# Vision block on eight cores: the last block's down product finished tile by tile, in four PSUM banks, with the order of the work set anew

## The diff under test

In the last block (m = 3) chunks 0 to 3 are multiplied as before, each for all tiles. Chunks 4 to 7 are multiplied by four calls of `down_tile`, one per tile, each with the eight products (four chunks, high and low) of its tile, and each with its own count on the semaphore. All four wait for the split of the last chunk. The tiles of this block lie in four banks, psM and psK, one to a bank, so that a tile can be read while another is written; the first product in a bank starts it. `center_out` waits for its tile alone. The calls of all engines stand in a new order.

```diff
+        def out_tile(m, t):
+            if m < GB_ - 1:
+                return psM[t // 2][:, (t % 2) * D:(t % 2 + 1) * D]
+            return (psM + psK)[t][:, 0:D]
+
+        def tile_done(m, t):
+            return NC * m + NC - HB + t + 1 if m == GB_ - 1 else NC * m + NC
...
                 def down(m, c):
                     if c == 0:
                         need(pe, S["m_out"], 1 - m)
+                        if m == GB_ - 1:
+                            pe.wait_ge(S["h2_done"], 2 * GB_)
                         need(pe, S["ksums_ready"], 1 - m)
                         need(pe, S["u_done"], T * m)
                     pe.wait_ge(S["glo_done"], NC * m + c + 1)
                     for t in range(T):
                         for ga in (g_hi, g_lo):
-                            ins = mm(psM[t // 2][:, (t % 2) * D:(t % 2 + 1) * D], ga[:, c % HB, t * P:(t + 1) * P], w2T[:, c, :],
-                                     start=(c == 0 and t % 2 == 0 and ga is g_hi), stop=(c == NC - 1 and ga is g_lo),
+                            ins = mm(out_tile(m, t), ga[:, c % HB, t * P:(t + 1) * P], w2T[:, c, :],
+                                     start=(c == 0 and (t % 2 == 0 or m == GB_ - 1) and ga is g_hi), stop=(c == NC - 1 and ga is g_lo),
                                      skip_group_check=True)
                     ins.then_inc(S["f2_done"], 1)
+
+                def down_tile(t):
+                    pe.wait_ge(S["glo_done"], NC * GB_)
+                    parts = [(c, ga) for c in range(NC - HB, NC) for ga in (g_hi, g_lo)]
+                    for k, (c, ga) in enumerate(parts):
+                        ins = mm(out_tile(GB_ - 1, t), ga[:, c % HB, t * P:(t + 1) * P], w2T[:, c, :], start=False,
+                                 stop=(k == len(parts) - 1), skip_group_check=True)
+                    ins.then_inc(S["f2_done"], 1)
...
                 transpose_g(3, 6, "glo_done", 29)
                 down(3, 3)
-                down(3, 4)
                 transpose_g(3, 7, "glo_done", 30)
-                down(3, 5)
-                down(3, 6)
-                down(3, 7)
+                down_tile(0)
+                down_tile(1)
+                down_tile(2)
+                down_tile(3)
...
                 def center_out(m, t):
                     dve.wait_ge(S["means_done"], m + 1)
-                    dve.wait_ge(S["f2_done"], NC * m + NC)
-                    stt(g[m % 2][:, t, 0:D], g2w_bc[:], smF[:, 0, t:t + 1], psM[t // 2][:, (t % 2) * D:(t % 2 + 1) * D],
+                    dve.wait_ge(S["f2_done"], tile_done(m, t))
+                    stt(g[m % 2][:, t, 0:D], g2w_bc[:], smF[:, 0, t:t + 1], out_tile(m, t),
                         ALU.mult, ALU.add).then_inc(S["u_done"], 1)
```

The end of VectorE's list, and samples of the new order in the lists of TensorE, ScalarE and VectorE:

```diff
                 center_out(3, 0)
+                scale_out(3, 0)
                 center_out(3, 1)
+                scale_out(3, 1)
                 center_out(3, 2)
-                scale_out(3, 0)
-                scale_out(3, 1)
+                scale_out(3, 2)
                 center_out(3, 3)
-                scale_out(3, 2)
                 scale_out(3, 3)
...
                 convolve(1, 1)
+                conv_bias()
                 convolve(1, 2)
                 convolve(1, 3)
                 convolve(1, 4)
+                spread_rows(0, "consts", 0)
                 convolve(1, 5)
-                conv_bias()
-                spread_rows(0, "consts", 0)
...
+                early_gelu()
                 load_columns()
                 diagonal(0)
...
                 convolve(0, 0)
-                norm_columns()
                 convolve(0, 1)
                 convolve(0, 2)
                 convolve(0, 3)
+                split_proj_bias()
                 convolve(0, 4)
```

More of the change, by code:

```diff
@@ L680, in _ @@
                 output_product(3, 1, "num_done", 16)
+                up(2, 4)
                 transpose_g(1, 7, "glo_done", 14)
+                down(1, 4)
+                down(1, 5)
+                up(2, 5)
                 transpose_g(2, 0, "glo_done", 15)
-                up(2, 4)
-                down(1, 5)
+                down(1, 6)
                 transpose_g(2, 1, "glo_done", 16)
-                up(2, 5)
-                down(1, 6)
                 down(1, 7)
+                up(2, 6)
                 transpose_g(2, 2, "glo_done", 17)
                 transpose_g(2, 3, "glo_done", 18)
-                up(2, 6)
                 up(2, 7)
@@ L905, in _ @@
                 gelu_y(3, 0)
+                high_weights()
+                norm_z(1, 0)
+                norm_z(1, 1)
+                take_xT(0, 0)
                 gelu_y(3, 1)
-                take_xT(0, 0)
+                square_y(3, 0)
                 take_xT(0, 1)
-                norm_z(1, 0)
-                high_weights()
-                square_y(3, 0)
                 square_y(3, 1)
-                norm_z(1, 1)
                 norm_z(1, 2)
                 norm_z(1, 3)
[L916 to L920, removed]
                 norm_z(2, 0)
                 norm_z(2, 1)
+                gelu_y(4, 0)
                 norm_z(2, 2)
+                square_y(4, 0)
+                gelu_y(4, 1)
+                square_y(4, 1)
+                take_xT(1, 0)
                 take_xT(1, 1)
@@ L927, in _ @@
                 gelu_y(5, 1)
+                square_y(5, 0)
+                square_y(5, 1)
                 take_xT(2, 0)
[L929 removed]
                 take_xT(2, 1)
[L931 removed]
                 exps(0)
@@ L976, in _ @@
                 take_xT(7, 0)
+                add_magnitudes(0)
+                weigh_h(0)
+                take_xT(7, 1)
+                exps(6)
                 add_magnitudes(1)
-                take_xT(7, 1)
-                weigh_h(0)
                 weigh_h(1)
                 weigh_h(2)
-                exps(6)
+                weigh_h(3)
                 exps(7)
-                weigh_h(3)
                 weigh_h(4)
-                exps(8)
                 weigh_h(5)
@@ L989, in _ @@
                 take_mT()
+                exps(8)
                 take_qT(0, 0)
                 take_qT(0, 1)
+                weigh_h(7)
                 exps(9)
@@ L1031, in _ @@
                 high_g(0, 3)
+                gelu_g(1, 0)
+                square_g(1, 0)
+                gelu_g(1, 1)
                 high_g(0, 4)
-                gelu_g(1, 0)
-                gelu_g(1, 1)
+                square_g(1, 1)
                 high_g(0, 5)
+                gelu_g(1, 2)
                 high_g(0, 6)
-                gelu_g(1, 2)
                 gelu_g(1, 3)
-                square_g(1, 0)
                 high_g(0, 7)
-                square_g(1, 1)
                 high_g(1, 0)
+                square_g(1, 2)
                 high_g(1, 1)
-                square_g(1, 2)
                 gelu_g(1, 4)
+                square_g(1, 3)
                 take_yT(3, 0)
+                take_yT(3, 1)
                 gelu_g(1, 5)
-                square_g(1, 3)
-                square_g(1, 4)
-                take_yT(3, 1)
                 gelu_g(1, 6)
                 high_g(1, 2)
+                high_g(1, 3)
+                square_g(1, 4)
                 square_g(1, 5)
-                high_g(1, 3)
+                high_x2(2, 0)
+                high_x2(2, 1)
                 gelu_g(1, 7)
@@ L1063, in _ @@
                 gelu_g(2, 1)
+                high_g(1, 6)
+                gelu_g(2, 2)
+                gelu_g(2, 3)
                 square_g(2, 0)
                 square_g(2, 1)
-                gelu_g(2, 2)
-                high_g(1, 6)
-                gelu_g(2, 3)
                 high_g(1, 7)
+                square_g(2, 2)
                 gelu_g(2, 4)
-                high_g(2, 0)
-                square_g(2, 2)
-                high_g(2, 1)
                 square_g(2, 3)
                 gelu_g(2, 5)
+                high_g(2, 0)
+                high_g(2, 1)
+                square_g(2, 4)
+                square_g(2, 5)
                 high_g(2, 2)
@@ L1320, in _ @@
                 epsilons(2)
+                centre_values(0)
                 power_z(2)
+                epsilons(3)
+                mean_z(2)
                 weigh(3, 1)
-                centre_values(0)
-                mean_z(2)
-                centre_values(1)
-                epsilons(3)
                 weigh(4, 0)
+                power_z(3)
                 weigh(4, 1)
+                weigh(5, 0)
                 epsilons(4)
-                power_z(3)
                 mean_z(3)
-                weigh(5, 0)
+                epsilons(5)
                 power_z(4)
-                epsilons(5)
                 mean_z(4)
                 normalise(0, 0)
+                centre_values(1)
                 normalise(0, 1)
                 weigh(5, 1)
-                power_z(5)
                 normalise(1, 0)
                 normalise(1, 1)
+                power_z(5)
                 mean_z(5)
+                epsilons(6)
```

(137 more changed lines are left out.)

239 lines of the change are left out of this document (104 added, 135 removed).

## The computation

```python
# tokens
y = depthwise_conv3x3(x) + conv_b
y = gelu(y @ proj_w.T + proj_b)
h = y * rsqrt(mean(y * y) + 1e-4) * norm_w
# linear attention, 16 heads
z = layernorm(h)
q, k, v = softmax(z @ Wq + bq), softmax(z @ Wk + bk), z @ Wv + bv
context = einsum("bhnd,bhne->bhde", k, v)
d_inv = 1 / (q * k.sum(tokens)).sum(-1)
h = h + ((q @ context) * d_inv + q) @ Wo + bo
# feed forward, hidden 1024, ternary weights
f = layernorm(layernorm(h)) * ln1_g + ln1_b
f = gelu(f @ ternary(w1).T + b1)
f = layernorm(f) * ln2_g + ln2_b
out = h + f @ ternary(w2).T + b2
```

## Baseline

| what | value |
|---|---|
| time, median of 3 (lowest, highest) | 226.24 us (226.1, 226.31) |
| the profiled execution, its time | 226.16 us |
| its span (slowest core) | 224.4 us |
| granted TensorE clock by core | 0.984 to 0.997 |
| busy: TensorE, VectorE, ScalarE, GpSimd | 94%, 83%, 71%, 58% of the span |
| TensorE busy, 36 to 60 us | 23.02 of 24.00 us |
| TensorE busy, 60 to 100 us | 40.00 of 40.00 us |
| TensorE busy, 100 to 140 us | 37.00 of 40.00 us |
| TensorE busy, 140 to 180 us | 39.94 of 40.00 us |
| TensorE busy, 180 to 218.8 us | 38.80 of 38.80 us |
| granted clock, 20 to 24 us, 24 to 28 us | 0.83, 0.74 |
| granted clock, all stretches from 28 to 218.8 us | 1.00 |

### One profiled run, no edit

The page is one execution under the profiler, slowest core; times in us unless marked ns, Lnnn a source line. Parts: engine busy times, 40 slices in busy tenths (PEclk is TensorE's granted clock), DMA queues, the critical chain, the costliest instruction groups (busy, mean ns, idle before and its releaser), DMA issues.

```text
span 224.4 us, 4358 instructions; the slowest of 8 cores (223.2 to 224.4 us)
## 1 busy us (share of the span) xinstructions
PE 210.3 (94%) x1450; PEld 162.1 (72%) x1450; DVE 185.3 (83%) x381; ACT 158.6 (71%) x369; POOL 130.3 (58%) x216
## 2 busy tenths in 40 slices
PE   7997979899999999999899999999999999999990
PEld 4752446688888888887667767687887777867780
DVE  0918499999979989898898897979889689978855
ACT  3866597998999893442441368997888778989940
POOL 6048898677898854730481979796850705107040
PEclk9999699999999999999999999999999999999999
DMA  6993000000000000000000000000000100020022
GB/s 153 258 377 145 3 4 0 0 0 3 0 4 0 0 3 1 0 0 3 0 0 3 1 0 3 1 0 4 0 0 32 65 3 0 1 76 22 0 96 93
DMA packets 4108, 7.61 MB, mean 34 GB/s; under 512 B 499, under 2 KB 2677, under 8 KB 3830
## 3 DMA queue, kind: packets, MB, share of 16 engines
q1 hardware_dynamic: 3936, 7.31, 10.1%
q10 hardware_dynamic: 150, 0.02, 0.1%
HBM read 5.23 MB, written 2.10 MB: 33 GB/s over the span
## 4 chain that ended last, share of the span: by engine, by line
PE 79%; DVE 11%; POOL 4%; issue 4%; DVEq 0%; ACT 0%; POOLq 0%
PE psM L486 12%; PE psM L356 12%; PE psP L467 12%; PE psK L347 9%; PE psX L475 6%; PE psM L302 5%; PE psK L447 5%; PE psK L426 3%; DVE psM L1476 2%; PE psP L318 2%; PE psX L270 2%; PE psX L435 2%; DVE mx L1510 2%; POOL xs L1194 2%; PE psX L330 2%
## 5 line engine op out<-in xcount | busy, mean ns | idle before, releaser
L467 PE MATMUL psP<-w1T,xs 128*128 128x512 f16 x128 | 31.2, 379 | 0.0
L356 PE MATMUL psM<-xs,e_keys 128*128 128x256 f32 x128 | 29.6, 380 | 0.3 <-POOL e_keys L1169 0.3
L486 PE MATMUL psM<-w2T,e_keys 128*128 128x256 f16 x128 | 29.3, 273 | 0.0
L486 PE MATMUL psM<-w2T,xs 128*128 128x256 f16 x128 | 29.2, 273 | 0.0
L1644 DVE SCALAR_TENSOR_TENSOR e_keys<-psX,g2c,xs 128x512 f16<-128x512 f32 x32 | 23.3, 744 | 7.0 <-ACT xs L855 7.0
L347 PE MATMUL psK<-wqk_hi,xT_hi 128*128 128x256 f16 x96 | 26.2, 272 | 1.0 <-DVE xs L1605 1.0
L855 ACT ACTIVATE xs<-psX,g2c 128x512 f16<-128x512 f32 x32 | 21.1, 684 | 8.0 <-PE psX L475 7.6
L347 PE MATMUL psK<-wqk_hi,xT_lo 128*128 128x256 f16 x96 | 26.2, 273 | 0.0
L347 PE MATMUL psK<-wqk_lo,xT_hi 128*128 128x256 f16 x96 | 26.2, 272 | 0.0
L356 PEld LDWEIGHTS psM<-xs,e_keys 128*128 128x128 f32 x128 | 23.5, 190 | 3.4 <-POOL e_keys L1169 0.6
L1562 DVE COPY psP<-b_bc 128x512 f32<-128x512 f32 x32 | 21.7, 688 | 3.5 <-ACT late L842 3.1
(11 more groups left out here) (180 smaller groups left out, 550.6 us busy)
## 6 DMA issues: line engine op xcount, KB each, us to landing
late<-in_w SPq DMA_DIRECT2D x2, 1024.0 KB, 12.2
out<-y SPq DMA_DIRECT2D x6, 256.0 KB, 2.2
xpad<-in_x SPq DMA_DIRECT2D x3, 264.0 KB, 6.7
late<-in_wqk SPq DMA_DIRECT2D x1, 512.0 KB, 8.1
b_bc<-in_b SPq DMA_DIRECT2D x1, 512.0 KB, 9.5
out<-y SPq DMA_DIRECT2D x4, 128.0 KB, 1.9
xpad<-in_x SPq DMA_DIRECT2D x1, 330.0 KB, 4.1
wv<-in_wv SPq DMA_DIRECT2D x1, 256.0 KB, 7.5
```

Of the source, the lines that this page charges most:

```text
L356: ins = mm(psM[0][:, h * D:(h + 1) * D], e_keys[:, a % ER, t, h * P:(h + 1) * P], xs[:, a % XR, t, :], start=(a == 0 and t == 0 and h == 0 ...
L467: ins = mm(psP[s % 2][:], xa[:, h, t * P:(t + 1) * P], w1T[:, h, n], start=False, stop=(k == len(parts) - 1), skip_group_check=True)
L486: ins = mm(psM[t // 2][:, (t % 2) * D:(t % 2 + 1) * D], ga[:, c % HB, t * P:(t + 1) * P], w2T[:, c, :], start=(c == 0 and t % 2 == 0 and g ...
```

## Measured

| what | before | changed |
|---|---|---|
| median (lowest to highest) | 226.03 us (225.67 to 226.47), 14 executions | 230.35 us (226.61 to 234.68), 14 executions |
| executions over 230 us | none | 8 |
| typical span of a core (median) | 223.8 us | 224.65 us |
| span of the slowest core in the profiled execution | 224.4 us | 231.2 us |

So there are two losses: about 1.1 us that the other executions show too, and more in every second one. The time follows the longest core plus 1.7 us. Of 15 executions whose cores are known, eight were long.

A forecast was written before the change was run, and what follows sets the result against it. The prediction took the kernel's end as a chain, not a full engine: 2.2 us gained after the last matmul minus 1.75 us lost, about 0.5 us, plus about 0.15 us from the new order, giving 225.6 us, range 224.2 to 226.9.

The forecast's parts named there:

- the new order's worth: All engines' calls in a new order: between 0.8 us gained and 1 us lost expected, about 0.15 us gained.
- the idle time of TensorE that the traces before showed: TensorE idle 3.0 us from 100 to 140 us, some 4 us more before 60 us, none from 140 to its matmuls' end.
- The tiles' sum: At the kernel's end: 2.2 us less after the last matmul, minus matmuls ending 1.75 us later, about 0.5 us gained.
- last split ends earlier: Last chunk's transpose no longer stands behind chunk 4, so its split ends near 217.0 us and not at 217.69.
- last split to the end of the last matmul: All 32 matmuls start only after the last split, at 0.11 us each, and end near 220.6, 1.75 us later than before.
- last matmul to the end of the last scaling: Only one centering and one scaling follow the last matmul, about 1.0 us with waits in place of 3.2 us.
- Half clock at the tiles: Rival: TensorE idles nearly 2 us before its last 32 matmuls; half clock costs some 3.5 us, 229.2 us; about 1 in 10.
- the mean clock of 0.97 in the stretch after the last matmul: The kernel before kept mean clock 0.97 over its 5.6 us idle tail, so half clock at the tiles got about 1 in 10.

## Afterwards

### Why the prediction was wrong

The prediction was 225.6 us: 0.5 us faster by the last block's product finished tile by tile, and 0.15 by the new order of the calls. The kernel took 230.35 us and before it 226.03. The time also lies outside the range that was given, 224.2 to 226.9.

**The main cause lies at the start, not at the end.** The new order puts a small product, of the bias, behind two taps of the convolution and no longer behind six. It waits for a small load that ScalarE issues at 2.5 us as its fourth; where a trace names it, it took 3.95 and 4.77 us from issue to landing. In the traced execution it had landed in time on half of the cores, and on the others TensorE waited for it, 0.4, 0.4, 1.2 and 2.2 us. After the wait of 2.2 us its granted clock was 0.50 from 10 to 15 us; three taps took 2.93 us and not 1.56, four took 3.60 and not 1.99, and the first projection began at 19.16 us and not at 12.04. That core took 231.2 us, the others 224.1 to 226.1. The wait of 2.2 us and what followed it cost 7 us. Since the slowest of eight cores counts, one or two such cores were enough in 8 of 15 executions.

Three runs show it. The changed kernel with the bias product and what hangs on it back in the old place took 226.72 us, without a core over 225.5 us. With its start wholly in the old order, and the new end and the rest of the new order kept, it took 225.95 us against 226.01 of the kernel before (ratio 0.9994, interval 0.998 to 1.0007). With the product left early but its load issued second instead of fourth, no core of the traced execution waited for it, none of 11 executions had a single core stretched, and the kernel lost 0.9 us against the kernel before on the same chip, and not 4.3. So of the 4.3 us, 3.6 are the early product's, by its late load and the clock, and about 0.8 the rest of the start's order. Moving the product alone in the kernel before gave 227.27 us, without the large stretch: six executions, and waits of 0.4 and 0.5 us in the traced one. Why the load came in time there isn't shown; one difference is that in the changed kernel ScalarE computes ahead of that load and issues it 0.36 us later (at 2.48, before at 2.12).

**The step that failed: the new order's worth, between 0.8 us gained and 1 lost.** It was sized by the idle time of TensorE that the traces before showed, and by its sum over a stretch. What an order can make the engine wait for newly was not priced: a call moved up in a list needs its operand earlier, and that operand's landing has a spread between cores. That an idle TensorE could be followed by half clock was named as a rival, at 1 in 10 and with 3.5 us, but only for the wait ahead of the tiles. The same mechanism struck elsewhere, with 7 us.

**The tiles' sum, 0.5 us gained, was too good.** It is the difference of what the tiles gain behind the last matmul and what they lose ahead of it. Measured with the new end alone in the kernel before:

| term | expected | measured |
|---|---|---|
| last split ends earlier, counted from the end of the sixth chunk's split | 0.69 us | 0.57 us |
| last split to the end of the last matmul, before 1.11 us | 3.5 to 3.6 us | 3.72 us |
| last matmul to the end of the last scaling, before 3.34 us | 1.05 us | 1.23 us |

The gain at the end is 3.34 − 1.23 = 2.11 us, the loss 3.72 − 1.11 − 0.57 = 2.04 us, the net 0.07 us, and it is the same on all eight cores of either trace within 0.02 us. The mechanism was right, every term was off by 0.1 to 0.2 us to the same side, and a difference of two terms of 2 us was left with nothing. The typical core (the median of all) gained 0.35 us (223.80 to 223.45); where the rest of that lies isn't shown. From the transpose of the fifth chunk to the last scaling the changed kernel, with its new order of the last chunks too, took 11.05 us and the kernel before 11.42.

**Half clock at the tiles was given too little.** With the new end alone the kernel took 226.76 us, ratio 1.0032 (1.0013 to 1.0051), and again 1.0048 (1.0024 to 1.0072): 23 of 176 cores took 225.4 us or more with a clock of 0.985, about 2 us over the typical one, in 14 of 22 executions. On the same two chips the kernel before, one execution of 261.9 us aside, had one core at 225.4 us or more in 39 executions. Filling the 1.6 us ahead of the tiles with products of zeros brought the ratio to 0.9997, on another chip. Lengthening them to 2.4 us gave 1.0065, not clear of 1.0048, but there the trace shows two of eight cores at a clock of 0.50 within the tiles. That the long cores at 1.6 us are the same thing is argued from this: no trace caught one. The 1 in 10 of the forecast is near one core's chance, 23 of 176; for the slowest of eight it was more than 1 in 2. Its price of 3.5 us was too high, since the low clock didn't last for all 32 matmuls: 1.7 us (5.39 against 3.72 from the last split to the last matmul). And the mean clock of 0.97 in the stretch after the last matmul, from which the low odds were drawn, has no bearing, as no matmul ran in it; on the seven other cores of the same trace it was 0.66 to 0.92. That trace held a better sign: after the idle time of 1.5 us near 21 us four of its eight cores had half clock.

The Trainium skill, page "TensorE: Matmul & The Clock Gate", section "Part 1: The HAM clock gate", says that a gate gives the array 1.2 GHz when it has been idle and 2.4 GHz when it has been busy, and that the moment of the change depends on where the work falls in a period that runs on its own, so that one kernel differs from run to run. The traces agree: with the same 2.4 us of idle time two cores fell to 0.50 and the others did not.

**What stays open.** With the start in the old order the changed kernel kept 1.6 us of idle time ahead of its tiles on all eight traced cores, and none of 88 cores was stretched, where the kernel with the new end alone, with the same 1.6 us, had 23 of 176. So the idle time alone doesn't settle it, and no run tells what does. How much of the changed kernel's own loss is half clock in the tiles isn't known either: the one traced core of it with a clock of 0.985 had waited 1.2 us at the bias product and had its half clock from 22 to 29 us. And which call of the rest of the start's order costs the 0.8 us was not looked for.

### What to carry to other kernels

Before a call is moved up in an engine's list, look up when its operand lands on every core, not on the one whose page is shown: a small load that came last of four was late on half of the cores, and with it issued earlier no traced core waited. Price a new idle time of TensorE by what its clock may do after it, here 2 us at the end and 7 at the start, and turn one core's chance into that of the slowest of all: 1 in 8 for a core was 14 of 22 for eight. And where a gain is the difference of two terms of 2 us, an error of 0.1 to 0.2 us in each of three terms is as large as the gain.

### What the runs showed of the hardware

- A wait of 2.2 us at the start was followed by half clock, and with it the core lost 7 us. After 1.5 us of idle time near 21 us half clock followed on 4 of 8 cores of the kernel before, and on all 8 with the bias product moved up. At the end an idle time of 2.4 us was followed by half clock on 2 of 8 cores; at 1.6 us, 23 of 176 cores were longer by 2 us with a lower mean clock in one kernel, and none of 88 in another.
- A load of 1 KB took 4.77 us from its issue to its landing, behind three others, while the DMA share was 0.65 and then 0.84 (0 to 5 and 5 to 10 us, core 7). The Trainium skill, page "DMA: Bandwidth & Descriptors", section "Latency and other measured facts", has the latency of HBM rise from 0.2 to 2 us at high load. That points the same way; the trace doesn't split the 4.77 us.
- A mean clock of 0.985 in place of 0.992 over a span of 225 us looks like nothing, but with the new end alone every core at 0.985 had lost 2 us. It isn't a sign by itself: in the kernel before, cores at 0.984 or 0.985 took 224.1 to 224.6 us, and the one traced had the later of its two stretches of half clock from 221 us on, after its last matmul. The spans of every core in every execution showed the loss, where the one profiled execution of the end alone twice showed none.
